# A decoder layer on one core: new slot tables, an unrolled loop of pairs, weights prepared among the first projections, identity turns on TensorE at both ends

**Trace summary.** One profiled execution on the slowest core, in us unless ns is written; L12 is line 12 of the kernel. 1 busy time (PEld: TensorE's weight loads), 2 busy tenths in 40 slices (PEclk: granted clock), 3 DMA queues, 4 the chain that ended last, 5 costly groups with the idle time before them and its releaser, 6 DMA issues.

```text
span 1476.7 us, 46131 instructions
## 1 busy us (share of the span) xinstructions
PE 1338.7 (91%) x13984; PEld 1067.1 (72%) x13984; DVE 1185.0 (80%) x2737; ACT 1060.9 (72%) x2182; POOL 1036.0 (70%) x1730
## 2 busy tenths in 40 slices
PE   4789999999999999999999999999999999999974
PEld 3557777777777777777777777777777877777753
DVE  2558888888888888888888888888888888888862
ACT  2457777777777777887777788777777877777753
POOL 2467777777777777777777777777776777777740
PEclk8899999999999999999999999999999999999975
DMA  3656556655555555565555556556555555555510
GB/s 92 109 114 115 97 114 121 123 108 123 119 95 117 122 117 109 123 126 93 115 115 117 110 123 120 97 115 121 116 116 123 112 99 114 122 115 105 106 34 29
DMA packets 183127, 161.03 MB, mean 109 GB/s; under 512 B 28400, under 2 KB 183089, under 8 KB 183089
## 3 DMA queue, kind: packets, MB, share of 16 engines
q1 hardware_dynamic: 183089, 160.55, 53.9%
HBM read 39.92 MB, written 16.78 MB: 38 GB/s over the span
## 4 chain that ended last, share of the span: by engine, by line
PE 46%; SPq 19%; ACT 11%; DMA 10%; issue 8%; DVE 4%; POOL 1%; ACTq 0%; DVEq 0%; POOLq 0%
SPq L335 12%; PE ps_head L754 10%; DMA stack<-negmax_t 9%; PE ps_av L877 8%; PE ps_st L939 6%; PE ps_max L960 6%; PE ps_tail L754 6%; PE ps_tail L837 4%; ACT p L526 3%; ACT o_sb L499 2%; PE ps_tail L858 2%; ACT parts L547 2%; SPq L328 2%; PE ps_tail L843 1%; ACT probs L575 1%
## 5 line engine op out<-in xcount | busy, mean ns | idle before, releaser
L722 DVE TENSOR_REDUCE rowmax<-ps_max 128x2 f32<-128x512 f32 (+1 forms) x768 | 510.7, 676 | 58.9 <-PE ps_max L960 57.6
L423 POOL TENSOR_SCALAR_AFFINE_SELECT probs<-probs 128x256 f32<-128x256 f32 (+1 forms) x768 | 367.4, 484 | 255.7 <-ACT probs L575 252.1
L575 ACT ACTIVATE probs<-ps_st 128x512 f32<-128x512 f32 x768 | 443.4, 587 | 107.7 <-PE ps_st L939 107.3
L939 PE MATMUL ps_st<-stack 98*128 98x256 bf16 (+1 forms) x2048 | 300.8, 249 | 57.9 <-DMA stack<-negmax_t 55.4
L960 PE MATMUL ps_max<-stack 128*128 128x128 bf16 (+1 forms) x3072 | 309.1, 223 | 6.8 <-DMA stack<-parts 4.7
L960 PEld LDWEIGHTS ps_max<-stack 128*128 128x128 bf16 (+1 forms) x3072 | 211.6, 99 | 62.3 <-issue 33.2
L877 PE MATMUL ps_av<-probs,v_ext 128*32 128x256 f32 (+1 forms) x4096 | 219.2, 338 | 1.6 <-POOL probs L423 1.6
L939 PEld LDWEIGHTS ps_st<-stack 98*128 98x128 bf16 x2048 | 143.6, 99 | 104.6 <-issue 79.0
L558 ACT ACTIVATE parts<-ps_head,bqk 128x512 bf16<-128x512 f32 x128 | 87.2, 681 | 130.3 <-PE ps_head L754 130.3
L877 PEld LDWEIGHTS ps_av<-probs,v_ext 128*32 128x32 f32 x4096 | 110.7, 111 | 86.1 <-issue 27.5
L444 POOL COPY parts<-parts 128x1024 bf16<-128x1024 bf16 x128 | 132.8, 1038 | 45.1 <-ACT parts L558 45.1
(11 more groups left out here) (116 smaller groups left out, 2833.0 us busy)
## 6 DMA issues: line engine op xcount, KB each, us to landing
stack<-parts SPq DMA_DIRECT2D x1024, 96.0 KB, 2.8
xt<-in_x SPq DMA_DIRECT2D x32, 512.0 KB, 4.8
xres<-in_x SPq DMA_DIRECT2D x32, 512.0 KB, 3.8
out<-o_sb SPq DMA_DIRECT2D x64, 256.0 KB, 2.1
ctx_sb<-in_ctx SPq DMA_DIRECT2D x32, 154.0 KB
stack<-zero_rows SPq DMA_DIRECT2D x128, 8.0 KB
stack<-negmax_t SPq DMA_DIRECT2D x128, 8.0 KB
stack<-mask_rows SPq DMA_DIRECT2D x1, 512.0 KB, 8.9
```

The costliest lines, as they stand in the source:

```text
L423: pool.affine_select(out=part, in_=part, compare_op=ALU.is_ge, fill=0.0, base=0, pattern=[[0, n], [1, P]], channel_multiplier=-1)\
L575: act.activation(probs[:, q % 2, s % 6, :], ps_st[s % 2][:, :], ACT.Exp, scale=SCALE).then_inc(exp_ok.sem, 1)
L722: dve.tensor_reduce(out, ps_max[n % 2][:, :].rearrange("p (j c) -> p j c", c=cols), axis=AX.X, op=ALU.max, negate=True).then_inc(max_ok.se ...
L939: last = pe.matmul(ps_st[s % 2][:, at:at + queries.stop - queries.start], stack[1][0:KROWS + 2, h, keys], stack[0][0:KROWS + 2, h, queries ...
```

**Starting point.**

- device time, median of 3: 1470.9 us
- device time of the profiled execution: 1478.43 us
- span of the profiled execution: 1476.7 us
- mean granted TensorE clock: 0.961
- TensorE busy: 1338.7 us (91%)
- VectorE busy: 1185.0 us (80%)
- ScalarE busy: 1060.9 us (72%)
- GpSimd busy: 1036.0 us (70%)
- DMA queue 1: bytes, share of 16 engines: 160.55 MB, 53.9%
- instruction queues q8, q14: packets, bytes: 38 packets, 0.48 MB

**Reference program.**

```python
# attention, on x
q, k, v = split(x @ Wq.T + bq), split(x @ Wk.T + bk), split(x @ Wv.T + bv)
attn = jnp.einsum('bhsd,bhtd->bhst', q, k) * scale
attn = jax.nn.softmax(jnp.where(causal, attn, -inf), axis=-1)
y = einsum('bhst,bhtd->bhsd', attn, v) -> B, S, E
x = _layernorm(x + y @ Wp.T + bp)
# attention on the context, one head
scores = einsum('bqd,bkd->bqk', x, ctx) - 1e9 * (~causal_mask)
x = _layernorm(x + einsum('bqv,bvd->bqd', softmax(scores), ctx))
# feed-forward, ternary weights
scale = jnp.maximum(jnp.mean(jnp.abs(weight)), EPS)
w_ternary = jnp.clip(jnp.round(weight / scale), -1.0, 1.0)
x = _layernorm(x + einsum('bsi,oi->bso', x, w_ternary * scale))
```

**Patch.** The slot tables are all new. `Fori` becomes a Python loop, so the body is written out for every pair. `xt` has three buffers and also serves as the residual, so that the load of `xres` goes. The five weights are no longer prepared in front of the loop but among the first pair's transposes and projections, with Wq, Wk and their biases on a semaphore of their own. For the last pair, mean, variance and normalisation are made for each batch by itself. `fill(n)` puts n transposes of the identity, written to `ps_max[0]` and read by nobody, on TensorE: in the first pair and in the last pair's tail.

```diff
-            with eng.Fori(3, NP - 2) as p:
+            for p in range(3, NP - 2):
                 iteration(p, load=True, head=True, main=True, tail=True, late=True)
...
-        MROW_SLOT = {19.75: 0, 26.75: 1, 32: 2, 43: 3}
+        MROW_SLOT = {20.25: 0, 28.75: 1, 29.75: 2, 33.75: 3}
-        STACK_SLOT = {5.5: (0, 0), 8.25: (0, 1), 9.75: (1, 1), 11: (1, 0), 19.5: (2, 0), 22: (2, 1),
-                      23.25: (3, 0), 27.25: (3, 1)}
-        X_SLOT = {2.5: 0}
-        RES_SLOT = {2.25: 0}
+        STACK_SLOT = {6: (0, 0), 7.5: (0, 1), 7.75: (1, 1), 14.5: (1, 0), 19.75: (2, 1), 23: (2, 0),
+                      26.75: (3, 0), 28.75: (3, 1)}
+        X_SLOT = {7.5: 0}
+        RES_SLOT = {1.5: 0}
-        NORM_SLOT = {13: (0, 0), 13.75: (0, 1), 24.25: (1, 0), 24.75: (1, 1), 35: (2, 0), 46.5: (2, 1)}
+        NORM_SLOT = {13: (0, 0), 13.75: (0, 1), 23.5: (1, 0), 27: (1, 1), 42.5: (2, 0), 43.5: (2, 1)}
-        STORE_SLOT = {36.25: 0, 44.75: 1}
+        STORE_SLOT = {40: 0, 46.5: 1}
...
@@ sync
-                        need_apart(sp, mm_xT, p + 1, 2)
-                        sp.dma_start(xt[:, :, :], x_tiles[:, bass.ds((p + 2) * KT, KT), :])\
-                            .then_inc(x_in.sem, 16)
+                        need_apart(sp, z_ok[0], p + 2 - XBUF, 2)
+                        sp.dma_start(xt[:, (p + 2) % XBUF, :, :], x_tiles[:, bass.ds((p + 2) * KT, KT), :])\
+                            .then_inc(x_in[(p + 2) % XBUF].sem, 16)
-                            need_apart(sp, z_ok[0], pair - 1, 2)
-                            sp.dma_start(xres[:, :, :], x_tiles[:, bass.ds(pair * KT, KT), :])\
-                                .then_inc(xres_in.sem, 16)
...
@@ vector
+            def aggregate(pair, ln, tiles, b):
+                need_apart(dve, stats_ok[ln], pair, b + 1)
+                for k in range(KT)[tiles]:
+                    last = dve.bn_aggr(mv[:, ln, k, :], bnst[:, ln, k, :])
+                last.then_inc(mv_ok[ln].sem, 1)
+                need(dve, mv_ok[ln], pair, b + 1 if pair == NP - 1 else 1)
...
@@ in STATS_SLOT
+                    if pair == NP - 1:
+                        aggregate(pair, ln, slice(T * b, T * b + T), b)
@@ in AGGR_SLOT
+                    if pair != NP - 1:
+                        aggregate(pair, ln, slice(0, KT), 1)
...
@@ tensor
+            def fill(n):
+                for _ in range(n):
+                    pe.transpose(ps_max[0][:, 0:P], ident[:, :], ident[:, :])
+            def first_xT(c):
+                if c == 0:
+                    pe.wait_ge(wqk_in.sem, WQK_IN)
+                    transpose_weights(0, w_raw[:, 0])
+                    transpose_weights(1, w_raw[:, 1])
+            def first_qk(n):
+                if n == 1:
+                    fill(5)
+                elif n == 2:
...
+                    transpose_weights(2, w_raw[:, 2])
+                elif n == 3:
...
+                    transpose_weights(3, wp_rows)
+                elif n == 4:
...
+                    transpose_weights(4, wf_q)
...
                 if a in H2T_SLOT:
                     b = H2T_SLOT[a]
+                    if pair == NP - 1:
+                        fill(16 if b == 0 else 6)
                     need(pe, norm_ok[1], pair, b + 1)
...
                 if a in FFN_SLOT:
+                        fill(3)
                 if a in H1T_SLOT:
+                        fill(10 if b == 0 else 3)
                 if a in SCORE_SLOT:
+                        fill(3)
                 if a in PT_SLOT:
+                        fill(8)
                 if a in XAV_SLOT:
+                        fill(3)
                 if a in XT_SLOT:
+                    if pair == 0 and c == 0:
+                        fill(8)
...
@@ in the iteration, first pair's maxima
+                        if pair == 0 and n == 0:
+                            fill(16)
+                            pe.wait_ge(mask_in, 32)
```

More of the change, by code:

```diff
@@ L44, in decoder_layer @@
     CP = 80
+    XBUF = 3
     SCALE = float(DH) ** -0.5
@@ L160, in decoder_layer @@
         wf_q, wf_n = h1[:, 0:EC, :], h1[:, EC:2 * EC, :]
-        W_IN = 16 * 16
+        WQK_IN, W_IN = 16 * 4, 16 * 12
+        wqk_in = Signal("wqk_in", 1, WQK_IN)
         w_in = Signal("w_in", 1, W_IN)
-        x_in = Signal("x_in", 1, 16)
-        xres_in = Signal("xres_in", 1, 16)
+        x_in = [Signal(f"x_in{n}", 1, 16) for n in range(XBUF)]
         ctx_landed = Signal("ctx_landed", 1, 16)
@@ new lines, in decoder_layer @@
+        MT_READ_SLOT = {21: 0, 27: 1, 32.25: 2, 39.25: 3}
+        MROW_SLOT = {20.25: 0, 28.75: 1, 29.75: 2, 33.75: 3}
+        AV_SLOT = {4.25: (0, 0), 7: (0, 1), 13: (1, 0), 13.75: (1, 1), 17.25: (2, 0), 17.75: (2, 1),
+                   22.25: (3, 0), 24.5: (3, 1)}
+        Y_SLOT = {7.75: 0, 13.75: 1, 17.5: 2, 25.25: 3}
+        DIV_SLOT = {9: 0, 17.25: 1, 18.75: 2, 24.75: 3}
+        YNT_SLOT = {28.25: 0, 30.25: 1}
+        YNT_HI_SLOT = {29.75: 0, 30.25: 1}
+        YNT_LO_SLOT = {28.5: 0, 29.25: 1}
@@ new lines, in decoder_layer @@
+        QK_REST_SLOT = {7.25: (0, 0), 9.5: (0, 1), 10.75: (1, 0), 15.75: (1, 1)}
+        QK_MID_SLOT = {7.75: (0, 0), 9.5: (0, 1), 13: (1, 0), 17: (1, 1)}
+        QK_COPY_SLOT = {5.5: (0, 0), 8.5: (0, 1), 15.5: (1, 0), 18.25: (1, 1)}
+        QK_LOW_SLOT = {8: (0, 0), 9.5: (0, 1), 11.75: (1, 0), 17.75: (1, 1)}
+        V_SLOT = {21.25: 0, 23.5: 1}
+        V_READ_SLOT = {22.75: 0, 24: 1}
+        PROJ_SLOT = {8: 0, 9.5: 1}
+        PROJ_READ_SLOT = {9.25: 0, 9.75: 1}
+        CTXT_SLOT = {11.75: 0}
@@ new lines, in decoder_layer @@
+        CTXT_READ_SLOT = {11.75: 0}
+        STATS_SLOT = {9.5: (0, 0), 10.5: (0, 1), 20.5: (1, 0), 21: (1, 1), 33: (2, 0), 36.5: (2, 1)}
+        AGGR_SLOT = {10.5: 0, 21.5: 1, 38.75: 2}
+        POW_SLOT = {11.5: 0, 22.75: 1, 39.5: 2}
+        NORM_SLOT = {13: (0, 0), 13.75: (0, 1), 23.5: (1, 0), 27: (1, 1), 42.5: (2, 0), 43.5: (2, 1)}
+        H1T_SLOT = {14.25: 0, 15: 1}
+        H1T_READ_SLOT = {14.5: 0, 15: 1}
+        SCORE_SLOT = {17: 0}
+        SCORE_MAX_SLOT = {16.25: 0}
+        SOFTMAX_SLOT = {17.25: 0}
@@ L288, in heads_at @@
+        PT_SLOT = {18: 0}
+        PT_READ_SLOT = {18.25: 0}
+        RSUM_SLOT = {19.25: 0}
+        XAV_SLOT = {20.25: 0, 20.75: 1}
+        XAV_READ_SLOT = {20: 0, 20.5: 1}
+        H2T_SLOT = {24.75: 0, 28.75: 1}
+        H2T_HI_SLOT = {24: 0, 29.25: 1}
+        H2T_LO_SLOT = {25.75: 0, 29.75: 1}
+        FFN_SLOT = {29.75: 0, 30.5: 1}
+        FFN_READ_SLOT = {31: 0, 31.25: 1}
+        STORE_SLOT = {40: 0, 46.5: 1}
         def heads_at(p, t, main, head):
@@ L475, in iteration @@
                             ln = POW_SLOT[a]
[L476 to L481, removed]
+                            n = PB if pair == NP - 1 else 1
+                            for b in range(n):
+                                tiles = slice(KT // n * b, KT // n * (b + 1))
+                                need(pool, var_ok[ln], pair, b + 1)
+                                pool.tensor_tensor(out=rstd[:, ln, tiles], in0=vareps[:, ln, tiles],
+                                                   in1=neg_half[:, tiles], op=ALU.pow).then_inc(rstd_ok[ln].sem, 1)
+                                need(pool, rstd_ok[ln], pair, b + 1)
+                                pool.tensor_tensor(out=shift[:, ln, tiles], in0=negmean[:, ln, tiles],
+                                                   in1=rstd[:, ln, tiles], op=ALU.mult).then_inc(shift_ok[ln].sem, 1)
             run(pool, iteration)
@@ L487, in _, with weight_high @@
         def _(act):
-            for i in range(5):
-                act.wait_ge(prep_mm, i + 2)
+            def weight_high(i):
+                act.wait_ge(prep_mm, i + 1 + (i >= 2))
                 dst = wfT if i == 4 else wT_hi[i]
-                act.activation(dst[:, :, :].rearrange("p c e -> p (c e)"), ps_tail[0][:, :] if i % 2 else ps_head[:, :],
+                act.activation(dst[:, :, :].rearrange("p c e -> p (c e)"), ps_tail[i % 2][:, :],
                                ACT.Copy).then_inc(prep_hi, 1)
@@ L496, in normalize @@
                 z = ln_tiles[ln]
-                need(act, shift_ok[ln], pair, 1)
+                need(act, shift_ok[ln], pair, b + 1 if pair == NP - 1 else 1)
                 for k in (T * b, T * b + 1):
@@ L548, in prepare @@
                                    ACT.Copy).then_inc(mid_ok.sem, 1)
+                    if pair == 0 and (c, i) != (0, 0):
+                        weight_high(2 * c + i + 1)
                 if a in XT_HI_SLOT:
@@ L552, in prepare @@
                     act.activation(xT_hi[:, c, :], ps_head[:, :], ACT.Copy).then_inc(xT_hi_ok.sem, 1)
+                    if pair == 0:
+                        weight_high(c)
                 if a in QK_HI_SLOT:
@@ L605, in _ @@
             step(dve.memset(v_ext[:, :, :, DH:DH + 1], 1.0))
[L606 to L621, removed]
+            def weight_low(i):
                 dve.wait_ge(prep_hi, i + 1)
```

(100 more changed lines are left out.)

80 lines of the change are left out of this document (20 added, 60 removed).

**Effect.** New time over old: 0.9614, so faster.

| | before | after |
|---|---|---|
| device time, median of 4 runs each | 1469.7 us | 1411.8 us |
| ratio, 95% interval | | 0.9614 (0.9558 to 0.9669) |
| device time of the profiled execution, its span | 1478.43, 1476.7 us | 1415.08, 1413.4 us |
| mean granted TensorE clock | 0.961 | 0.985 |
| instructions in the profile | 46131 | 39310 |

Some executions of a kernel fall into a slower state; the times and ratios of the experiments leave them out. The span is 63.3 us shorter: 14.5 us at the start, 47.6 in the middle, 1.2 at the end. These three stretches are the measure of all that follows. First the kernel before by them, then the kernel after; the columns are the stretch, its length, busy us (instructions) of TensorE, of its weight loads, VectorE, ScalarE and GpSimd, the granted clock, DMA share and GB/s.

The account below looks back on a forecast made before the run. TensorE was taken to bound the steady state, busy 604.29 of 640 us, with most of the rest waiting for the row of maxima. 1470.9 - 33 - 10 - 8 gave about 1420 us, range 1388 to 1456.

Parts of the forecast that it names:

- The middle: Steady state: 30 to 35 of the 50.8 us that score matmuls wait for the row of negated maxima come back.
- a store whose normalisation comes later: SyncE's in-order queue: store at slot 44.75 waits for normalisation at 46.5, making the row late; moving it frees the row.
- the fetching of its code: Steady state, not-faster case: unrolled streams of 27 bodies fetched on the copies' queues; 2 us per pair, time near 1480.
- The start: First transpose of x, at 24.57 us behind all weights, would wait only for x: about 10 us back.
- The tail: Last 37 us: identity turns may raise the clock, and normalising each batch by itself allows overlap: about 8 us back.

**Why the prediction was right in its size and wrong in its reason.**

**The total.** 1420 us was forecast and 1411.8 measured; the direction and the stretch that carries it (the middle, from the first to the last exponential of the scores) were right. That the sum came so close is in part luck: the terms missed in both directions. The main cause of the measured outcome is two edits together, the new slot tables and the loop written out: in the kernel before, these two alone took the time from 1476.2 to 1427.8 us and the middle from 1367.0 to 1310.1.

**The middle: 33 us forecast, 47.6 measured.** For each quad of heads SyncE copies a row of negated maxima (8 KB) into the stack, for which the second score matmul waits. The forecast took the wait for the second quad's row, 50.8 us in 31 waits, as what would be won, and that wait did go to 0.2 us. Since other waits came, TensorE's idle time fell by 27 us; the other 20.5 us are busy time, for which the forecast had no term. Its reason failed: it said that the row is late because SyncE stands at a store whose normalisation comes later. With that store alone moved behind its normalisation the kernel took 1487.6 us against 1478.6 before on the same chip, and the wait stayed at 47.9 us. The row was late because it rode behind data: it was issued within 0.27 us of its maxima, so SyncE hardly held it, but right after loads of 512, 154 and 512 KB, at 0.98 DMA share, and took 4.38 us (median) where the other quads' rows took 1.94 to 2.33. With the loads alone put behind the row, it landed in 2.00 us, the wait was gone from the list, and the kernel took 1456.6 us instead of 1478.6. The forecast had named the loads as time on SyncE's queue and not as traffic in front of 8 KB.

**A term that was missing: the clock.** Behind a wait of this kind the granted clock fell to 0.50, that is 1.2 GHz, for some microseconds. Ten stretches of 40 us at 0.96 lack 1.6 us of full-speed work each, two more 1.6 us together: by these rows, about 18 us as an estimate. In the kernel with the loads behind the row the clock is 1.00 from 120 to 1360 us. The Trainium skill, "TensorE: Matmul & The Clock Gate", section "HAM oscillation — how this bites in real kernels", describes a loop whose matmuls fall back to the slow clock at each wait for a DMA. The trace agrees in kind, but only in some iterations. One execution comes close to showing its price by itself: with the store alone moved, the kernel's fastest one had the same wait for the row and the same idle time (84.2 us, 83.2 before), but only 3 stretches at 0.96, and TensorE was busy 12.2 us less. That agrees with 1.6 us for each fall. Not all agrees: with the loads behind the row the clock was back, and TensorE's busy time in the middle fell by only 7.2 us, with the tables and the written-out loop by 19.7. So the clock's share of the 20.5 us is an estimate, and why the loads' kernel gained less busy time stays open.

**The loop.** The forecast gave the unrolling no term of its own and feared the fetching of its code. The loop written out alone brought the kernel to 1452.8 us from 1478.6, with 193 instruction packets instead of 38. The tables alone brought it to 1458.0, both together to 1427.8 (from 1476.2, on another chip): 25.8, 20.6 and 48.4 us, so the two add up. With the tables alone no load stood ahead of the row, but SyncE issued it 1.74 us (median) after its maxima, and TensorE still waited 45.5 us for the row and the stack copies. With both, SyncE issued it after 0.68 us, and these two waits came to 8.6 us, with 8.9 more in the same place for which the profile names no releaser. So the copies now come in an order in which no small, urgent row follows large loads, and they come early enough. That the latter is owed to fewer register and branch instructions (39156 instructions of all engines in the profile of the loop written out, 46131 before) is read from the count and was not isolated. The Trainium skill, "Runtime: NRT & Kernel Launch", section "Instruction fetch mechanics", holds that instructions are fetched ahead in straight order, and that a taken branch to code outside the pages at hand stalls until its page has been fetched. The runs agree in direction, and none shows such a stall by itself.

**The start: 10 us forecast, 14.5 measured.** The first score exponential starts at 42.9 us instead of 57.4. Every kernel with the weights prepared in front of the loop began at 57 to 60 us, every one with the weights prepared among the first pair's projections at 42 to 46.

**The tail: 8 us forecast, 1.2 measured.** The forecast counted on transposes of the identity that nobody reads ("turns"), to raise the clock, and on normalising each batch of the last pair by itself. The turns did raise the clock of the last stretch (0.73 to 0.77 with them, 0.62 without), and it took 49.6 to 51.1 us with them and 52.2 without, so they are worth 1 to 3 us. In the kernel after, the chain that ended last spends 25.8 of these 51.1 us on VectorE, ScalarE and GpSimd and 19.6 on TensorE, whose clock the turns raise. The forecast left out that the new tables cost something here: in the kernel before they made the last stretch longer, 55.5 us alone and 55.9 with the loop written out, instead of 52.3. The rest of the change brought it back to 52.2 even without turns; what normalising by batch has in that was not measured by itself.

**The turns in the first pair.** The forecast took them as free. The kernel without them took 1400.4 us, the kernel with all turns 1411.2, on chips on which the kernel before took 1476.2 and 1478.6; the difference lies in the middle (1307.2 against 1318.8 us). The intervals of the two ratios (0.9451 to 0.9551, 0.9502 to 0.9575) still overlap, but two profiles with and two without put the 12 us in the same place.

**What to carry to other kernels.**

When a small copy is late, look at what its queue carries right ahead of it and at the DMA share while it is on its way, before blaming whatever the issuing engine waited for: a wait of an in-order queue can be slack. A chain through that queue shows only that it was ready last, not by how much; hold the issue against the moment at which its data was ready. Moving bulk loads to a stretch where no urgent copy follows is a change of a few table entries, and a wait taken off the matmul engine may return the clock that fell behind it as well. Work that nobody reads belongs only where nothing after it can shift; measure each place by itself.

**What the runs showed of the hardware.**

- An 8 KB copy issued right behind 1.18 MB on the same queue took 3.96 to 5.00 us from its issue to its landing in the kernel before (28 copies), and 1.94 to 2.33 us where no load was issued in the 3 us ahead of it. The Trainium skill, "DMA: Bandwidth & Descriptors", section "Queues, rings and completion order", says that each DMA engine takes the descriptors of one ring in order; the trace agrees.
- After a stretch of 2 us in which TensorE was busy for 0.22 us, the clock stayed at 1.00 at first, fell to 0.76 and 0.50 over the next 4 us, and was back at 0.89 in the 2 us after that. By the stretches of 40 us it fell in about one pair in three, not behind each such wait, of which the longest took 2.3 us.
- The same 128x4 VectorE operation took 311 ns on average, and 725 ns once a GpSimd addition of 128x1024 elements had been moved to another slot. In the second kernel it took 1.03 to 1.16 us beside GpSimd's work on `parts` (L450, 29 cases) and 0.17 us where GpSimd was idle (one case, and three before).
- 29 transposes of the identity whose output nobody reads, in the first 45 us of the program, went with 10 to 12 us more idle time of TensorE in the following 1307 us.
